# A ViT block with a routed feed-forward: folded key weights, smaller last groups, two-step root, shorter top ten, new engine orders

## The chip, the cores and the metric

One core of a Trainium2 chip runs the whole program. The metric is device time in microseconds (us), lower is better. The five engines work side by side and meet at semaphores: TensorE (PE, its weight loads PEld), VectorE (DVE), ScalarE (ACT), GpSimd (POOL) and SyncE (SP), which issues most DMAs.

## The reference, cut to what matters

Sixteen pictures of 3 x 96 x 96 become 36 patch rows each; with a class row and one more token row there are 38 rows of 256 numbers per picture, 608 in all.

```
h = concat(cls_tok, concat(class_token, patches(x) @ W_lin.T + b_lin) + position)
h = h + attention(layernorm(h))
h = h + ffn(layernorm(h))

attention: 16 heads of 16 numbers, q = xh Wq^T / 4, k = xh Wk^T / 4, v = xh Wv^T, causal softmax, @ Wu.T + bu
ffn: scores = softmax(x @ router_w.T) over 8 experts; in each picture each expert takes
     its best 10 of the 38 rows, computes gelu(rows @ w1 + b1) @ w2 + b2, times the score,
     and adds the result to the rows it was taken from
```

## The kernel before, in words

*Tiling.* Rows are worked in groups of three pictures (114 rows, `GB` = 3); the sixth group has one picture (38 rows). Attention is worked in eight pairs of pictures. All arithmetic is in 32 bits but for the causal mask and the slot numbers. Each engine has one hand-written order of instructions and a helper for each step; semaphores carry the dependences, so the order of the calls in an engine's block is the schedule. All products on TensorE go through one helper, line 913.

*First half.* `patches(g)` forms the rows of a group in 6 steps; `add_rows`, `row_stats`, `mean_var`, `var_eps` (VectorE, L514 to L535) give the variance; `first_rstd` (ScalarE, logarithm and exponential, L328, L330) a first inverse root; `newton_square`, `newton_factor`, `newton_apply` (VectorE, L541 to L552) one Newton step; `normalise` (L565) the rows `xn`, written with the numbers of the heads in another order in the first norm. SyncE copies them as values into `vz` by 32 small DMAs (L238). `transpose_rows` and `take_xnT` bring the transposed rows to SBUF; `project_q` and `project_k` multiply them by the query and key weights, for units of one, one, two and two groups; `take_q` copies queries, `spread_k` writes the keys four times, each time with other heads zeroed (`km`), two of four on VectorE for the first two units and else on ScalarE.

*Pairs.* For pair p: `scores` (mask products and eight key-query products, into one pair of PSUM banks), `subtract_max` (VectorE, L593 maximum and L598 subtraction), `weights` (ScalarE exponential, L387), `weight_sums` and `weight_factors` (VectorE, L605, L612), `divide_weights` (GpSimd, L290), `transpose_weights`, `take_pT`, `weigh_values`, `take_yT`, and for a whole group `attention_out`, whose sum with the residual (GpSimd `residual`, L284) starts the second norm. On TensorE the order of a pair in the middle of the stage is

```
            scores(4)
            weigh_values(2)
            attention_out(0)
            keep_warm_pt(6, 3)
            transpose_weights(3)

            scores(5)
```

`keep_warm(n, bank)` issues n products of the identity with itself whose result nobody reads; 62 of them are in the program.

*Second half.* `route` gives router logits of a group. Routing runs in two sets, groups 0 to 2 and 3 to 5 (`SETS`): softmax, `spread_router` (scores of a picture and expert on one partition), ten VectorE steps for the best ten (`best_eight` to `slot_numbers`, with comparison to the tenth value and two running counts so that equal values are taken in order), `spread_slots`, `slots_back`, `select`, and on TensorE `gather`. The first layer of expert 0 is computed for the first nine pictures (`SLOTS_A`) before and between the steps of the second set, and for the other seven with expert 1. Then the experts alternate, first layer (`chunk1`, 8 chunks of 128 hidden units, gelu on ScalarE, L485) and second layer (`layer2`), with weights loaded four experts ahead. The results are transposed, weighted by the gates (`transpose_gates` prepared these ahead of expert 1) and added to the rows; six stores end the program.

## Time and profile before

| what | value |
|---|---|
| time of the runs | 179.35 us median of 3 (179.07 to 182.2) |
| profiled execution | 177.29 us, span 175.4 us, mean granted TensorE clock 0.961 |
| TensorE matmul / weight load busy | 162.5 us (93%) / 143.6 us (82%) |
| VectorE, ScalarE, GpSimd busy | 73.1, 62.4, 23.2 us |

The span runs from the first to the last instruction; the time outside it is the difference to the profiled execution's time. Granted clock is in parts of full speed. Busy shares are averages over stages with different limits.

### The profile page before, as it was taken

What the parts mean: (1) busy time and instruction counts of PE and PEld (TensorE: products, weight loads), DVE (VectorE), ACT (ScalarE), POOL (GpSimd) and SP (SyncE); (2) the same over time, 40 slices, a digit from 0 to 9 for tenths busy, and PEclk for the clock granted to TensorE, in tenths of its full rate; (3) what the DMA queues carried; (4) which work ended last, traced back from release to release, by engine and by line L of the source; (5) the groups of instructions that cost most, each with busy time, mean ns of one, the idle gap of its engine ahead of it and who ended that gap; (6) DMA issues with size and microseconds to landing.
All of it is one profiled execution on the core that took longest, in us unless ns stands there. A gap on an engine that the chain in (4) does not pass through costs nothing.

```text
span 175.4 us, 3712 instructions
## 1 busy us (share of the span) xinstructions
PE 162.5 (93%) x1500; PEld 143.6 (82%) x1500; DVE 73.1 (42%) x246; ACT 62.4 (36%) x168; POOL 23.2 (13%) x30
## 2 busy tenths in 40 slices
PE   6797898999899999969999999999999999999980
PEld 4485776688688896969979999999999899999950
DVE  0166993893977854943641020202025520202250
ACT  0124454737434532135315607070704207070030
POOL 8351044042221120210110000000000000000000
PEclk9999999999999999995579999999999999999996
DMA  5990375717993000000000158493936000000012
GB/s 161 399 326 23 69 245 222 253 42 227 428 419 146 4 0 4 0 2 0 0 0 4 21 219 314 168 331 148 331 151 239 0 4 0 0 0 4 0 50 94
DMA packets 6832, 22.11 MB, mean 126 GB/s; under 512 B 1024, under 2 KB 3488, under 8 KB 4768
## 3 DMA queue, kind: packets, MB, share of 16 engines
q1 hardware_dynamic: 5952, 20.64, 32.6%
q10 hardware_dynamic: 864, 1.24, 2.0%
q8 instruction: 12, 0.20, 0.4%
q14 instruction: 4, 0.03, 0.1%
HBM read 20.64 MB, written 0.62 MB: 121 GB/s over the span
## 4 chain that ended last, share of the span: by engine, by line
PE 82%; DVE 8%; DMA 4%; issue 2%; ACT 1%; SPq 1%; DVEq 0%; ACTq 0%
PE psum L913 82%; DMA xps<-xp_dram 4%; DVE km L587 1%; DVE pr L598 1%; DVE mx L593 1%; DVE xn L565 1%; SPq L223 1%; DVE stat L525 1%; ACT tokT L397 1%; DVE nt L541 0%; ACT km L358 0%; DVE h L519 0%; DVE rstd L552 0%; DVE nt L547 0%; DVE lall L716 0%
## 5 line engine op out<-in xcount | busy, mean ns | idle before, releaser
L913 PE MATMUL psum<-tokT,w1s 128*128 128x160 f32 (+2 forms) x288 | 42.9, 306 | 1.4 <-ACT tokT L397 1.4
L485 ACT ACTIVATE km<-psum,b1s 128x160 f32<-128x160 f32 (+2 forms) x72 | 27.1, 379 | 45.2 <-PE psum L913 40.8
L913 PEld LDWEIGHTS psum<-tokT,w1s 128*128 128x128 f32 x288 | 40.7, 201 | 1.7 <-issue 1.5
L913 PE MATMUL psum<-km,w2s 128*128 128x160 f32 x256 | 36.1, 300 | 0.0
L913 PEld LDWEIGHTS psum<-km,w2s 128*128 128x128 f32 x256 | 35.1, 190 | 0.5 <-issue 0.4
L881 DVE TENSOR_SCALAR xps<-psum,b2s 128x150 f32<-128x150 f32 x16 | 6.0, 373 | 56.7 <-PE psum L913 56.7
L913 PE MATMUL psum<-wls,xps 128*114 128x256 f32 (+1 forms) x72 | 17.9, 386 | 1.5 <-DMA xps<-xp_dram 1.5
L913 PEld LDWEIGHTS psum<-wls,xps 128*114 128x114 f32 (+1 forms) x72 | 11.2, 167 | 6.2 <-DMA xps<-xp_dram 2.6
L913 PE MATMUL psum<-const 128*128 128x128 f32 x124 | 15.9, 280 | 0.0
L913 PEld LDWEIGHTS psum<-const 128*128 128x128 f32 x124 | 14.7, 192 | 0.2
L290 POOL TENSOR_TENSOR pr<-pr,wrec 128x608 f32<-128x608 f32 x8 | 9.7, 1208 | 33.3 <-DVE wrec L612 33.3
L593 DVE TENSOR_REDUCE mx<-psum 128x16 f32<-128x608 f32 x8 | 6.2, 777 | 5.0 <-PE psum L913 5.0
L387 ACT ACTIVATE pr<-pr 128x608 f32<-128x608 f32 x8 | 5.7, 710 | 5.8 <-DVE pr L598 5.8
L335 ACT ACTIVATE xnT<-psum 128x228 f32<-128x228 f32 (+1 forms) x12 | 4.0, 338 | 8.6 <-PE psum L913 8.5
L371 ACT ACTIVATE pT<-psum 76x608 f32<-76x608 f32 x8 | 5.3, 669 | 4.9 <-PE psum L913 4.8
L913 PEld LDWEIGHTS psum<-pT,vz 76*32 76x32 f32 x256 | 5.0, 158 | 2.5 <-issue 2.1
L328 ACT ACTIVATE lnv<-ve 114x1 f32<-114x1 f32 (+1 forms) x12 | 2.4, 204 | 12.2 <-DVE ve L535 12.2
L913 PE MATMUL psum<-pT,vz 76*32 76x38 f32 x256 | 6.1, 236 | 0.7 <-issue 0.7
L913 PE MATMUL psum<-shared,xn 114*128 114x240 f32 (+1 forms) x24 | 6.7, 428 | 0.0
L598 DVE TENSOR_TENSOR pr<-psum,mx 128x608 f32<-128x608 f32 x8 | 6.3, 792 | 0.7
L913 PE MATMUL psum<-wc,yT 128*114 128x256 f32 (+1 forms) x24 | 6.5, 394 | 0.2 <-ACT yT L376 0.2
L913 PE MATMUL psum<-wls,vz 120*114 120x256 f32 (+1 forms) x24 | 6.6, 385 | 0.0
(89 smaller groups left out, 173.0 us busy)
## 6 DMA issues: line engine op xcount, KB each, us to landing
w1s<-w_dram SPq DMA_DIRECT2D x8, 1024.0 KB, 6.9
w2s<-w_dram SPq DMA_DIRECT2D x8, 1024.0 KB, 4.8
xps<-xp_dram SPq DMA_DIRECT2D x4, 342.0 KB, 7.8
wls<-wl_dram SPq DMA_DIRECT2D x3, 256.0 KB, 4.6
vz<-xn SPq DMA_DIRECT2D x32, 19.0 KB
out_dram<-hb SPq DMA_DIRECT2D x5, 114.0 KB
xps<-xp_dram ACTq DMA_DIRECT2D x1, 342.0 KB, 4.3
const<-consts_dram ACTq DMA_DIRECT2D x1, 295.5 KB, 6.7
```

Source lines behind the costliest of these rows:

```text
L223: sp.dma_start(wls[:, 2 * i:2 * i + 2, :], wl[:, 2 * i:2 * i + 2, :]).then_inc(in_wl[i], 16)
L290: nc.gpsimd.tensor_tensor(weights, weights, wrec[:, p % 2, :].unsqueeze(2).to_broadcast([128, HEADS, S]), ALU.mult).then_inc(norm_done, 1)
L328: nc.scalar.activation(lnv[0:n, g:g + 1], ve[0:n, g:g + 1], ACT.Ln).then_inc(ln_done, 1)
L335: nc.scalar.activation(xnT[:, :, g * GT:g * GT + n], bank[T_BANK[norm][g]][:, 0:2 * n].rearrange("p (c t) -> p c t", c=2), ACT.Copy).then_ ...
L371: nc.scalar.activation(pT[0:2 * S, p % 2, :, :], psum[0:2 * S, PT0:PT0 + 2, 0:DOUBLES * S], ACT.Copy).then_inc(pt_done, 1)
L387: nc.scalar.activation(pr[:, p % 2, :, :, :], pr[:, p % 2, :, :, :], ACT.Exp).then_inc(exp_done, 1)
L397: nc.scalar.activation(tokT[:, :, :, g * GB * CAP:g * GB * CAP + n], bank[GATHER_BANK[g]][:, 0:2 * E * n].rearrange("p (c e s) -> p c e s" ...
L485: nc.scalar.activation(gT[:, e % 2, c, a:b], bank[F1_BANK[i % 4]][:, 0:b - a], ACT.Gelu, bias=b1s[:, e * NH + c:e * NH + c + 1]).then_inc( ...
L593: nc.vector.tensor_reduce(mx[:, p % 2, :].rearrange("p (f h) -> p f h", f=2), scores_ps, AX.X, ALU.max).then_inc(mx_done, 1)
L598: nc.vector.tensor_tensor(pr[:, p % 2, :, :, :].rearrange("p (f m) c i -> p f (m c) i", f=2), scores_ps, mx[:, p % 2, :].rearrange("p (f h ...
L881: nc.vector.tensor_scalar(yeT[:, c, e // 4, 0:4 * full].rearrange("p (g e s) -> p g e s", g=G - 1, e=4)[:, :, e % 4, :], bank[F2_BANK[c]][ ...
L913: return nc.tensor.matmul(out_, lhsT, rhs, start=start, stop=stop, **kw)
```

## The change: what it does

Groups have 3, 3, 3, 3, 2, 2 pictures, routing sets are groups 0 to 3 and 4 to 5. The query and key weights are multiplied with each other once on the chip (`fold_scores`, `take_wqk`), so that scores are products of the folded keys with the transposed rows themselves; `project_q` and `take_q` are gone, and `project_k` runs for each group. `spread_k` is one VectorE operation for group 0 and four ScalarE copies for each other group. `normalise` writes rows in their plain order, and GpSimd writes the reordered copy `xv` (`value_rows`) that the value DMAs read. The logarithm takes the variance with eps as its bias, GpSimd forms minus half of variance plus eps (`half_variance`), and the Newton step is two VectorE operations. In the top ten, the best eight and then the next two are replaced by -1 and the replaced places are counted. Maximum and subtraction (`row_max`, `subtract_max`) are placed apart. Expert 0 is computed for all pictures at once, after both routing sets. All orders are new; 60 keep-warm products are in the program.

The core of the diff (of VectorE's and ScalarE's new orders only the steps are told here: between the softmax steps of one pair stand those of the next and the norms' steps; on ScalarE the 20 key copies stand singly or in twos between exponentials):

```diff
+PICS = (3, 3, 3, 3, 2, 2)
+FIRST = (0, 3, 6, 9, 12, 14)
+GB = max(PICS)
 GT = GB * S
-G = -(-B // GB)
-GTP = G * GT
+G = len(PICS)
...
+SETS = ((0, 4), (4, 6))
+SET_ROWS = [sum(PICS[a:b]) * E for a, b in SETS]
...
+            def half_variance(g, norm):
+
+                n = rows(g)
+                pool.wait_ge(mv_done[norm], g + 1)
+                if norm == 1:
+                    pool.wait_ge(nt_done[0], g + 1)
+                nc.gpsimd.tensor_scalar(hve[0:n, g:g + 1], mv[0:n, g, 1:2], -0.5, -0.5 * EPS, ALU.mult,
+                                        ALU.add).then_inc(hve_done[norm], 1)
+
+            def value_rows(g):
+
+                n = rows(g)
+                pool.wait_ge(xn_done[0], g + 1)
+                nc.gpsimd.tensor_copy(xv[0:n, g, :].rearrange("p (f o t) -> p f t o", f=2, t=8),
+                                      xn[0:n, g, :].rearrange("p (f t o) -> p f t o", f=2, t=8)).then_inc(xv_done, 1)
...
+            half_variance(0, 0)
+            value_rows(0)
             residual(0)
+            half_variance(1, 0)
+            value_rows(1)
             residual(1)
+            half_variance(2, 0)
+            divide_weights(0)
+            half_variance(3, 0)
+            value_rows(2)
             residual(2)
-            divide_weights(0)
+            value_rows(3)
+            divide_weights(1)
             residual(3)
-            divide_weights(1)
+            half_variance(4, 0)
+            divide_weights(2)
+            value_rows(4)
             residual(4)
-            divide_weights(2)
+            divide_weights(3)
+            half_variance(5, 0)
+            divide_weights(4)
+            value_rows(5)
             residual(5)
-            for p in range(3, PAIRS):
-                divide_weights(p)
+            divide_weights(5)
+            half_variance(0, 1)
+            half_variance(1, 1)
+            divide_weights(6)
+            half_variance(2, 1)
+            divide_weights(7)
+            half_variance(3, 1)
+            half_variance(4, 1)
+            half_variance(5, 1)
...
+            def log_variance(g, norm):
+                n = rows(g)
+                act.wait_ge(mv_done[norm], g + 1)
+                if norm == 0 and g == 0:
+                    act.wait_ge(in_const, 16)
+                nc.scalar.activation(lnv[0:n, g:g + 1], mv[0:n, g, 1:2], ACT.Ln,
+                                     bias=const[0:n, C_EPS:C_EPS + 1]).then_inc(ln_done[norm], 1)
+
             def first_rstd(g, norm):
 
                 n = rows(g)
-                act.wait_ge(ve_done, norm * G + g + 1)
-                nc.scalar.activation(lnv[0:n, g:g + 1], ve[0:n, g:g + 1], ACT.Ln).then_inc(ln_done, 1)
-                act.wait_ge(ln_done, norm * G + g + 1)
-                nc.scalar.activation(r0[0:n, g:g + 1], lnv[0:n, g:g + 1], ACT.Exp, scale=-0.5).then_inc(r0_done, 1)
+                act.wait_ge(ln_done[norm], g + 1)
+                if norm == 1:
+                    act.wait_ge(rstd_done[0], g + 1)
+                nc.scalar.activation(r0[0:n, g:g + 1], lnv[0:n, g:g + 1], ACT.Exp, scale=-0.5).then_inc(r0_done[norm], 1)
...
+            def take_wqk():
+                act.wait_ge(wqk_ps, 1)
+                nc.scalar.activation(bda[:], bank[Y_BANK][:, 0:128], ACT.Copy).then_inc(wqk_done, 1)
+
+            def spread_k(g, m):
+                n = rows(g)
+                if m == 0:
+                    act.wait_ge(k_ps, g + 1)
+                nc.scalar.activation(km[:, :, m, row0(g):row0(g) + n],
+                                     bank[K_BANK[g]][:, 0:2 * n].rearrange("p (c t) -> p c t", c=2),
+                                     ACT.Copy, scale=const[:, C_KM + m:C_KM + m + 1]).then_inc(km_act, 1)
...
+                nc.vector.scalar_tensor_tensor(nt[0:n, g:g + 1], r0[0:n, g:g + 1], hve[0:n, g:g + 1], r0[0:n, g:g + 1],
+                                               ALU.mult, ALU.mult).then_inc(nt_done[norm], 1)
...
+                nc.vector.scalar_tensor_tensor(rstd[0:n, g:g + 1], nt[0:n, g:g + 1], 1.5, r0[0:n, g:g + 1],
+                                               ALU.add, ALU.mult).then_inc(rstd_done[norm], 1)
...
+            def spread_k(g):
+                n = rows(g)
+                dve.wait_ge(k_ps, g + 1)
+                dve.wait_ge(in_const, 16)
+                nc.vector.tensor_tensor(
+                    km[:, :, :, row0(g):row0(g) + n],
+                    bank[K_BANK[g]][:, 0:2 * n].rearrange("p (c t) -> p c t", c=2).unsqueeze(2).to_broadcast(
+                        [128, 2, 4, n]),
+                    const[:, C_KM:C_KM + 4].unsqueeze(1).unsqueeze(3).to_broadcast([128, 2, 4, n]),
+                    ALU.mult).then_inc(km_dve, 1)
...
+            def keep_two(k):
+                dve.wait_ge(topk_done[k], 3)
+                nc.vector.memset(top[r, k, 1, CAP - 8:8], 2.0).then_inc(topk_done[k], 1)
+            def without_best_ten(k):
+                dve.wait_ge(topk_done[k], 4)
+                nc.vector.match_replace(rv3[r, k, :], top[r, k, 1, :], rv2[r, k, :], -1.0).then_inc(topk_done[k], 1)
+            def picks(k):
+                dve.wait_ge(topk_done[k], 5)
+                nc.vector.tensor_scalar(picked[r, k, :], rv3[r, k, :], 0.0, None, ALU.is_lt).then_inc(topk_done[k], 1)
...
+            def fold_scores():
+                pe.wait_ge(in_bd, 16)
+                mm(bank[Y_BANK][:, 0:128], bds[:, 1, :], bds[:, 0, :]).then_inc(wqk_ps, 1)
...
+            def project_k(g):
+                n = rows(g)
+                pe.wait_ge(xnt_done[0], g + 1)
+                if g == 0:
+                    pe.wait_ge(wqk_done, 1)
+                if g == 2:
+                    pe.wait_ge(h_done[0], 4)
+                if g == 5:
+                    pe.wait_ge(km_act, 16)
+                    last = mm(bank[K_BANK[g]][:, c * n:c * n + n], bda[:], xnT[:, c, row0(g):row0(g) + n])
+                last.then_inc(k_ps, 1)
...
```

TensorE's new order, up to the second layer of expert 0 (lines that are taken out are left out here):

```diff
             patches(1)
+            fold_scores()
+            patches(2, range(0, 1))
             transpose_rows(0, 0)
+            patches(2, range(1, 2))
             project_k(0)
+            patches(2, range(2, 6))
+            patches(3, range(0, 1))
+            scores(0)
+            patches(3, range(1, 2))
             transpose_rows(1, 0)
+            patches(3, range(2, 4))
             project_k(1)
+            patches(3, range(4, 6))
+            patches(4, range(0, 2))
+            fold_values()
+            scores(1)
+            patches(4, range(2, 4))
             transpose_rows(2, 0)
             transpose_weights(0)
+            patches(4, range(4, 5))
+            project_k(2)
+            scores(2)
             transpose_rows(3, 0)
+            patches(4, range(5, 6))
             weigh_values(0)
+            project_k(3)
+            patches(5, range(0, 2))
+            scores(3)
             transpose_weights(1)
+            patches(5, range(2, 5))
+            weigh_values(1)
+            scores(4)
+            transpose_weights(2)
+            patches(5, range(5, 6))
             transpose_rows(4, 0)
+            attention_out(0)
+            project_k(4)
+            weigh_values(2)
+            scores(5)
+            transpose_weights(3)
+            attention_out(1)
+            weigh_values(3)
+            scores(6)
             transpose_rows(5, 0)
             transpose_weights(4)
+            keep_warm_pt(3, 5)
+            project_k(5)
+            weigh_values(4)
+            keep_warm_pt(3, 5)
+            scores(7)
+            transpose_weights(5)
+            attention_out(2)
+            weigh_values(5)
+            keep_warm_pt(3, 6)
+            transpose_weights(6)
+            weigh_values(6)
+            keep_warm_pt(4, 7)
+            attention_out(3)
+            attention_out(4)
+            transpose_weights(7)
+            keep_warm(4, S0)
             transpose_rows(0, 1)
+            transpose_rows(1, 1)
+            transpose_rows(2, 1)
+            weigh_values(7)
             route(0)
             route(1)
             route(2)
+            keep_warm(4, S0)
+            attention_out(5)
+            transpose_rows(3, 1)
+            transpose_rows(4, 1)
+            keep_warm(3, S0)
+            route(3)
+            route(4)
             keep_warm(8, S0)
+            transpose_rows(5, 1)
+            keep_warm(3, S0)
+            route(5)
+            keep_warm(3, S0)
             spread_router(0)
+            keep_warm(8, S0)
+            spread_router(1)
             keep_warm(10, S0)
             slots_back(0)
+            keep_warm(4, S0 + 1)
             gather(0)
             gather(1)
             gather(2)
             slots_back(1)
             gather(3)
             gather(4)
             gather(5)
+            pe.wait_ge(in_w1[0], 16)
             pe.wait_ge(gather_act, 3)
             pe.wait_ge(gather_dve, 3)
             for c in range(NH):
+                chunk1(0, c)
+            pe.wait_ge(in_w1[1], 16)
+            transpose_gates(0)
+            for c in range(2):
+                chunk1(1, c)
+            transpose_gates(1)
+            for c in range(2, 4):
+                chunk1(1, c)
+            transpose_gates(2)
+            for c in range(4, NH):
+                chunk1(1, c)
```

## Rows read from the trace of the kernel before

**Rows 1.** The chain that ended last, page, shares of the span by engine:

```profile
PE 82%; DVE 8%; DMA 4%; issue 2%; ACT 1%; SPq 1%; DVEq 0%; ACTq 0%
```

**Rows 2.** Windows by stage: length, busy PE, PEld, DVE, ACT, POOL, PEclk, DMA share, GB/s:

```profile
16.30:55.50 39.20, 37.12 (x550) 29.34 (x550) 29.67 (x77) 20.82 (x52) 10.02 (x10) 1.00 0.63 229
55.50:78.70 23.20, 21.50 (x279) 18.64 (x278) 15.18 (x65) 7.45 (x27) 4.18 (x5) 1.00 0.01 2
78.70:92.00 13.30, 13.30 (x65) 11.62 (x65) 6.49 (x31) 4.32 (x10) 1.41 (x3) 0.62 0.00 0
92.00:100.06 8.06, 8.06 (x65) 7.95 (x64) 0.88 (x6) 5.29 (x15) 0.00 (x0) 1.00 0.01 2
100.06:170.60 70.54, 69.93 (x497) 66.98 (x496) 15.38 (x50) 21.00 (x55) 0.00 (x0) 1.00 0.33 122
170.60:175.40 4.80, 0.00 (x0) 0.00 (x0) 0.00 (x0) 0.00 (x0) 0.00 (x0) 0.63 0.30 98
```

**Rows 3.** Windows around the end of the first gathers, same columns:

```profile
77.00:78.00 1.00, 0.26 (x3) 0.17 (x2) 0.36 (x2) 0.70 (x3) 0.00 (x0) 1.00 0.00 0
78.00:79.00 1.00, 0.31 (x3) 0.34 (x4) 0.39 (x3) 0.51 (x2) 0.00 (x0) 1.00 0.00 0
79.50:80.00 0.50, 0.50 (x6) 0.50 (x5) 0.09 (x1) 0.50 (x1) 0.00 (x0) 0.70 0.00 0
```

**Rows 4.** Timeline of TensorE: start us, us, engine, line, operation, count:

```profile
8.68 3.71 PE L913 MATMUL psum<-wls,xps 128*114 128x256 f32 x16 [0.53 <-DMA xps<-xp_dram]
...
13.29 1.04 PE L913 MATMUL psum<-xnT,bds 128*128 128x114 f32 x8
...
41.38 0.72 PE L913 MATMUL psum<-pT,vz 76*32 76x38 f32 x32
42.02 1.12 PE L913 MATMUL psum<-wc,yT 128*114 128x256 f32 x4
42.98 1.50 PE L913 MATMUL psum<-const 128*128 128x128 f32 x12
44.41 0.50 PE L913 MATMUL psum<-const,pr 38*76 38x38 f32 x16
44.84 0.32 PE L913 MATMUL psum<-constb 38*64 38x304 bf16 x4
44.99 0.69 PE L913 MATMUL psum<-km,qT 64*64 64x152 f32 x16
...
73.60 1.80 PE L913 MATMUL psum<-shared,xn 114*128 114x240 f32 x8
```

**Rows 5.** Groups of instructions by form: count, then busy us, mean ns:

```profile
L290 POOL TENSOR_TENSOR pr<-pr,wrec 128x608 f32<-128x608 f32 x8 | 9.7, 1208 | 33.3 <-DVE wrec L612 33.3
...
L598 DVE TENSOR_TENSOR pr<-psum,mx 128x608 f32<-128x608 f32 x8 | 6.3, 792 | 0.7
L593 DVE TENSOR_REDUCE mx<-psum 128x16 f32<-128x608 f32 x8 | 6.2, 777 | 5.0 <-PE psum L913 5.0
...
L387 ACT ACTIVATE pr<-pr 128x608 f32<-128x608 f32 x8 | 5.7, 710 | 5.8 <-DVE pr L598 5.8
...
L913 PE MATMUL psum<-const,xn 114*128 114x114 f32 x20 | 3.9, 275 | 1.1 <-DVE xn L565 1.1
...
L913 PE MATMUL psum<-rws,xnT 128*114 128x8 f32 x24 | 3.2, 242 | 0.0
```

**Rows 6.** Groups as before, and the line of the square: minimum, median, maximum ns:

```profile
L284 POOL TENSOR_TENSOR hb<-h,bus 114x256 f32<-114x256 f32 x5 | 3.6, 728 | 5.4 <-DVE h L514 3.6 <-DMA bus<-bu_dram 1.8
...
L519 DVE TENSOR_TENSOR h<-psum,hb 114x256 f32<-114x256 f32 x5 | 2.1, 420 | 4.0 <-PE psum L913 4.0
...
L535 DVE TENSOR_SCALAR ve<-mv 114x1 f32<-114x1 f32 x10 | 1.5, 151 | 0.3
...
L541 DVE SCALAR_TENSOR_TENSOR nt<-r,ve x12: 200/210/566, 10.0 to 73.1; 114x1 f32<-114x1 f32 x10, 38x1 f32<-38x1 f32 x2
```

**Rows 7.** Groups as before: a dense expert's first layer:

```profile
L913 PE MATMUL psum<-tokT,w1s 128*128 128x160 f32 x224 | 34.3, 301 | 0.0
```

More of the change, by code:

```diff
@@ L265, in _ @@
                 sp.wait_ge(ob_done, G + g + 1)
[L266 removed]
+                sp.dma_start(out[row0(g):row0(g) + rows(g), :], ob[0:rows(g), g, :]).then_inc(stored, 16)
             sp.wait_ge(stored, 16 * G)
@@ L441, in _ @@
+            spread_k(4, 2)
+            spread_k(4, 3)
+            take_pT(3)
+            log_variance(5, 0)
+            first_rstd(5, 0)
+            weights(5)
+            take_yT(3)
+            take_xnT(5, 0)
+            take_pT(4)
+            spread_k(5, 0)
+            spread_k(5, 1)
+            spread_k(5, 2)
+            weights(6)
+            spread_k(5, 3)
+            take_yT(4)
+            log_variance(0, 1)
             first_rstd(0, 1)
-            take_yT(3)
-            weights(5)
```

823 lines of the change are left out of this document (328 added, 495 removed).

## The prediction

> **What bounds the kernel now.** I read the chain of waits first, then the time by stages, then single stretches. The chain [rows 1] names TensorE for 82% of the span, but that share mixes stages with different limits. The stages [rows 2]: attention for pairs 0 to 6 (16.3 to 55.5 us), last pair, second norm and first routing set (to 78.7), expert 0 for nine pictures mixed with the second routing set (to 92.0), the rest of expert 0 and expert 1 (to 100.06), the dense experts (to 170.6), the store. From 92.0 on TensorE never rests and nothing else sets the end. Before it TensorE also looks full, 37.12 of 39.2 us, but part is padding: 28 of the 62 keep-warm products are issued before scores of pair 7, each about 0.25 us [rows 4], 7 us. What paces that stage is the order: a pair's weight transposes stand between two score blocks, so scores of pair p+1 wait for the division of pair p-1, at the end of a chain of maximum, subtraction, exponential, sum, reciprocal and division (0.78, 0.79, 0.71, 0.78 again, 0.25 and 1.21 us [rows 5]; the reciprocal's 0.25 is an estimate from its size beside the small operations of [rows 6]). Then the routing: TensorE idles most of 77 to 79 us, and between 79.5 and 80 its granted clock goes to the lower of its two levels, 1.2 instead of 2.4 GHz [rows 3]. The mean of 0.62 over the 13.3 us after 78.7 [rows 2] means (1 - 0.62)/0.5 x 13.3 = 10.1 us at half clock, at most 5.05 us lost. So three things can give way: the pair's period, the routing detour, the low clock.
>
> **The change, part by part.** The point to find is T, the moment from which TensorE runs experts without rest (92.0 now). I price TensorE's new order from unit durations, because the new order puts one more pair between a division and the transposes that need it, and maximum, subtraction, sum, reciprocal and exponential of one pair (0.78 + 0.79 + 0.78 + 0.25 + 0.71 = 3.3 us, [rows 5]) then run under TensorE's work for another, of about 4 us.
>
> *Start.* The first normalised rows come 0.5 us earlier: the step that adds eps and the factor step go (0.15 us each [rows 6], plus hand-overs), and the row order is plain. Keys of group 0 become one VectorE operation of 912 elements in place of four of 228 on two engines: between 0.8 (VectorE's two now) and 1.2 us (0.79 x 912/608 [rows 5]); I take 1.1, nearest to the tensor-tensor row. The query projection and copy that preceded it go. The one extra product that folds the weights is 128 columns, one keep-warm, 0.25 us, behind patches 1 that wait for their load anyway. Scores 0 issue at about 15.3 instead of 16.3 (bounds 14.8 to 16.0).
>
> *Scores 0 to scores 7.* Unit prices from [rows 4]: a patch step 3.71/8 = 0.46 less drain, 0.44; a projection of one group 0.52 (0.36 for two pictures); weighing values 0.64 (41.38 to 42.02); output product 0.9; keep-warm 0.25; weight transposes 0.43 (44.41 to 44.84); scores 0.84 (44.84 to the end of their last products); row transposes 3.9/10 = 0.39 [rows 5]. The new list between those points: 7 scores 5.9, 17 patch steps 7.5, 5 row transposes 1.95, 5 key projections 2.3, value fold 0.8 (four records of 256 columns, as an output product has), 5 weight transposes 2.15, 5 weighings 3.2, 2 outputs 1.8, 6 keep-warms 1.5: 27.1 us. Gone against now: 22 keep-warms (5.5), the query projections (as many records as the key projections had, some 2.6), outputs that moved behind scores 7. I add the 2.1 us of idle that this window has now [rows 2]. Scores 7 then issue at 15.3 + 29.2 = 44.5, now near 55.5.
>
> Do the other engines keep up? ScalarE loses four query copies and gains 20 key copies in exchange for its 12 and VectorE's 4: about even, 20.82 us busy in 39.2 now [rows 2]. VectorE loses 12 x 2 steps of 0.15 us and four key copies. GpSimd gains 12 half variances and six value copies. Their price is not in the trace: a value copy lies between 0.42 (VectorE's pass over as many elements) and 0.73 (GpSimd's two-input one [rows 6]), a half variance between 0.1 and 0.73 as it is one column; I take 0.7 and 0.3, near GpSimd's row, in all 8 us beside 10.02 of 39.2 busy. Cover: a half variance runs beside the two ScalarE steps that give the first root, so it costs nothing if GpSimd is free; where it stands behind a division (1.21 us) VectorE's square waits, and behind that square all VectorE work of the next pair. Value copies delay the value DMAs by 0.7 us; SyncE has 32 of these and the weight loads queued behind them, all wanted several microseconds later; nothing is added to the path.
>
> [Rows 6] show what GpSimd traffic does to VectorE: the square takes 0.21 us in the middle and 0.57 at worst, and the same residual-like addition takes 0.73 us on GpSimd against 0.42 on VectorE. The Trainium skill, page "GPSIMD Engine Reference", section "Engine selection", says elementwise work belongs on VectorE, GpSimd being about 2x slower for two inputs, and its "Specifications" has the SBUF interface shared with VectorE. The ratio here, 1.7, agrees roughly.
>
> *Scores 7 to T.* Until output 5: scores 0.84, 3 weight transposes 1.3, 3 outputs (2 to 4) 2.7, 3 weighings 1.9, 15 keep-warms 3.75, 3 row transposes 1.2, 3 router products 1.5 (3.2/6 = 0.53 each with drain [rows 5]): 13.2, plus the 1.7 us of idle of 55.5 to 78.7 [rows 2]. From output 5: 0.9, 39 keep-warms 9.75, 3 transposes 1.2, 3 router products 1.5, spreading and slots 1.6 (estimate, like router products), gathers 4 x 0.9 [rows 4] and 2 x 0.6, hand-over of the last copy 0.6: 20.35. The routing chain on VectorE runs under those keep-warms; the top ten loses two steps of about 0.2 us for each set, hidden too. T = 44.5 + 14.9 + 20.35 = 79.75.
>
> *From T.* Expert 0 is no longer cut in two, so its nine pictures' part is no longer ahead of T: 16 chunks x 4 records x 34.3/224 us [rows 7] = 9.8, and 12 gate transposes instead of none, 1.4 (a third of a keep-warm each at least, 0.25 at most: 1.0 to 3.0): 11.2 against 8.06. Then 70.54 and 4.80 as now [rows 2]; the last store is 76 rows instead of 38, 0 to 0.5 us. Span 79.75 + 11.2 + 70.54 + 4.8 = 166.3 against 175.4. The profiled execution took 177.29, 1.89 more than its span, and the median of the runs, 179.35, is 2.06 above that. Carried over: 166.3 + 1.89 + 2.06 = 170.2 us.
>
> **The rivals.**
> *The clock falls once more* (174.5). For it: padding is placed by hand, thin instructions fill the routing, and after the last gather TensorE waits 0.6 us. Against: the idle 1.4 us ahead of the present fall [rows 3] has no like in the new order. Price up to 5.05 us; part would fall on padding, so 4.3: 174.5.
> *GpSimd becomes what the norms wait for* (173). The page named above would lead here. As a mechanism: 12 half variances and six copies at 0.73 each are 13 us more in its queue, and collisions of 0.36 us (0.57 - 0.21) at up to 8 of 12 squares are 2.9 us on VectorE. Against: GpSimd is idle three quarters of the attention window [rows 2]. 170.2 + 2.9 = 173.
> *The order doesn't shorten the pairs* (179.4). Copies of keys stand between exponentials in ScalarE's queue; if each holds back the softmax, seven pairs go on taking 39.2 us instead of 29.2: 180.2, less the 0.8 us that the fewer small steps of the second norm save. Against: ScalarE is busy just over half the window.
> *Slower* (185). The removed padding, 22 products, lets the clock fall in the attention stage itself, around scores 4, where row and weight transposes and 38-column products fill TensorE. Each stretch like the present one costs up to 5.05 us; 182.9 (2% slower) needs 12.7 us, so it decides from the third stretch: 170.2 + 3 x 5.05 = 185. Against: TensorE's list there is nearly gapless, and the 2.1 us of idle that this stage has now left its clock at 1.00 [rows 2].
>
> **How the numbers follow.** Forecast (167 to 173.5) 0.62, clock 0.16, GpSimd 0.09, no shortening 0.08, slower 0.05. Predicted 170.2. The low end: the start at 14.8, and waits of 1 us instead of 3.8 give 166.9, taken as 166.5; the high end takes in the clock and GpSimd, 176, and leaves the last two out. A measurement of this kernel tells 2%, 3.6 us, from no change: faster means under 175.8. Forecast, GpSimd and most of the clock rival lie there: 0.85; within 2%: 0.10; slower: 0.05.
>
> **What would show it.** Scores 7 issue at 44 to 46 us; keep-warms before it 1.5 us in all; the granted clock at 1.00 up to the first expert product; that product at 78 to 82; from there to the end 86 to 87 us. I am wrong if the clock row dips, if VectorE's squares wait for GpSimd, if ScalarE's exponentials start late behind key copies, or if the transposes among the first chunks hold up the gelus, which starts with a table load.

## The result

The changed kernel takes 0.9238 of the time of the kernel before, 95% interval 0.9209 to 0.9268: some 165.5 us against 179.2. Its four runs took 165.36, 165.61, 168.42 and 168.59 us (median 167.01); the upper two, at a mean granted clock of 0.966 against 0.988 and 0.989, are left out of the ratio, as are such executions of the kernel before. The profiled execution took 165.36 us, its span is 163.5. The forecast was 170.2 (166.5 to 176): right in sign, and 13.7 us came where 9.15 were forecast, so the time lies 1 us under the low end.

The kernel after by stage, the same columns as [rows 2]: first rows, scores 0 to scores 7, to the output product of pair 5, to T, expert 0, the dense experts, the store.

```profile
8.64:16.88 8.24, 8.22 (x40) 6.28 (x39) 4.67 (x13) 1.56 (x6) 2.25 (x6) 1.00 0.56 193
16.88:46.17 29.29, 27.43 (x471) 20.33 (x470) 25.44 (x57) 19.02 (x52) 14.74 (x22) 1.00 0.43 134
46.17:59.91 13.74, 12.70 (x224) 10.78 (x225) 9.23 (x30) 6.53 (x24) 3.10 (x5) 1.00 0.90 375
59.91:77.99 18.08, 17.40 (x145) 16.24 (x143) 11.17 (x49) 3.73 (x13) 3.40 (x7) 1.00 0.00 1
77.99:88.34 10.35, 10.16 (x76) 9.90 (x77) 2.32 (x12) 6.82 (x16) 0.00 (x0) 1.00 0.30 103
88.34:158.34 70.00, 69.39 (x498) 67.11 (x496) 15.39 (x50) 21.10 (x56) 0.00 (x0) 1.00 0.28 108
158.34:163.50 5.16, 0.00 (x0) 0.00 (x0) 0.00 (x1) 0.00 (x0) 0.00 (x0) 0.63 0.28 94
```

The granted clock stands at 1.00, that is 2.4 GHz, in each stage before the store; before, expert 0 ran at a mean of 0.62 [rows 2]. From scores 0 (16.65 before, 16.88 after) to the end of the span it is 158.75 us before and 146.62 after, 12.13 less. Of these 9.54 come from the pairs: scores 0 to scores 7 is 38.83 us before (to 55.48) and 29.29 after. Another 2.41 come from scores 7 to layer 2 of expert 0, the point from which both programs run the same chunks: 44.58 before (to 100.06), 42.17 after. The dense experts and the store give 0.18.

The page of the kernel after, the granted clock in 40 slices and the chain by engine (against [rows 1]):

```profile
PEclk9999999999999999999999999999999999999995
...
PE 76%; DVE 9%; ACT 5%; issue 4%; DMA 3%; DVEq 0%; ACTq 0%
```

TensorE still sets the end, but a smaller share of it: ScalarE goes from 1% to 5% of the chain. What the share hides is in the timeline of TensorE: start, us, line, operation, count, and in brackets the idle time just before and what ended it. From scores 6 on, then the routing:

```profile
40.20 0.32 PE L935 MATMUL psum<-constb 38*64 38x304 bf16 x4
...
42.82 0.94 PE L935 MATMUL psum<-const 128*128 128x128 f32 x6 [0.76 <-ACT pT L399]
...
46.17 0.32 PE L935 MATMUL psum<-constb 38*64 38x304 bf16 x4 [0.49 <-ACT km L386]
...
51.47 0.73 PE L935 MATMUL psum<-pT,vz 76*32 76x38 f32 x32 [1.04 <-ACT yT L404]
...
61.82 0.75 PE L935 MATMUL psum<-rws,xnT 128*114 128x8 f32 x8
62.42 2.03 PE L935 MATMUL psum<-const 128*128 128x128 f32 x16
64.29 0.30 PE L935 MATMUL psum<-const,xn 76*128 76x76 f32 x2
64.43 0.88 PE L935 MATMUL psum<-const 128*128 128x128 f32 x6
65.14 0.38 PE L935 MATMUL psum<-rws,xnT 128*76 128x8 f32 x4
65.37 0.91 PE L935 MATMUL psum<-const 128*128 128x128 f32 x6
...
77.99 2.41 PE L935 MATMUL psum<-tokT,w1s 128*128 128x160 f32 x16 [0.68 <-DVE tokT L757]
```

The longer waits of the pairs are now for ScalarE's copies (0.76, 0.49, 1.04 us). In the trace of before, too, no wait of TensorE between scores 0 and scores 7 ends with a division: they are 0.56 and 0.45 us for ScalarE's copies, 0.22 for normalised rows and 0.70 that no engine ends. The row from 62.42 is padding, eight keep-warm products of two records each. Read a price from start to start: 64.29 - 62.42 = 1.87 us for eight, 0.23 each. The duration in the row, 2.03, holds the drain too, and so does that of a router product: the row at 65.14 says 0.38, the next one begins 0.23 later.

### The profile page after: what moved, and what is told of

Its sections match the earlier page's. It is cut to its first block, busy times and chain, and to the rows that moved or that the text cites. A ratio compares the mean times of both kernels' runs of the same rounds, so it can differ in the third digit from the quotient of the medians.

```text
span 163.5 us, 3604 instructions
## 1 busy us (share of the span) xinstructions
PE 151.6 (93%) x1458; PEld 135.1 (83%) x1458; DVE 68.5 (42%) x211; ACT 60.0 (37%) x165; POOL 28.5 (17%) x47
## 4 chain that ended last, share of the span: by engine, by line
PE 76%; DVE 9%; ACT 5%; issue 4%; DMA 3%; DVEq 0%; ACTq 0%
PE psum L935 76%; DMA xps<-xp_dram 3%; DVE hb L914 2%; ACT km L386 2%; DVE mx L618 1%; DVE nt L577 1%; ACT pr L416 1%; ACT pT L399 1%; ACT L531 1%; DVE rstd L583 1%; DVE xn L592 1%; DVE wsum L632 1%; DVE pr L625 1%; DVE stat L565 0%; DVE h L554 0%
## 5 line engine op out<-in xcount | busy, mean ns | idle before, releaser
L531 ACT ACTIVATE km<-psum,b1s 128x160 f32<-128x160 f32 x64 | 24.9, 394 | 40.3 <-PE psum L935 34.2
L935 PE MATMUL psum<-tokT,w1s 128*128 128x160 f32 x256 | 38.0, 300 | 0.9 <-DVE tokT L757 0.7
L935 PEld LDWEIGHTS psum<-tokT,w1s 128*128 128x128 f32 x256 | 35.5, 190 | 1.4 <-issue 0.9
L901 DVE TENSOR_SCALAR xps<-psum,b2s 128x120 f32<-128x120 f32 x16 | 5.5, 343 | 50.5 <-PE psum L935 50.5
L935 PE MATMUL psum<-wls,xps 128*114 128x256 f32 (+1 forms) x72 | 20.2, 419 | 1.2 <-DMA xps<-xp_dram 1.2
L935 PE MATMUL psum<-const 128*128 128x128 f32 x120 | 16.6, 284 | 0.8 <-ACT pT L399 0.8
L935 PEld LDWEIGHTS psum<-wls,xps 128*114 128x114 f32 (+1 forms) x72 | 12.5, 188 | 5.2 <-DMA xps<-xp_dram 1.9
L386 ACT ACTIVATE km<-psum,const 128x228 f32<-128x228 f32 (+1 forms) x20 | 7.6, 425 | 2.7 <-PE psum L935 2.7
L632 DVE TENSOR_REDUCE wsum<-pr 128x16 f32<-128x608 f32 x8 | 6.2, 779 | 2.6 <-ACT pr L416 2.6
L554 DVE TENSOR_TENSOR h<-psum,add_a 114x256 f32<-114x256 f32 (+1 forms) x6 | 2.5, 416 | 9.1 <-PE psum L935 9.1
```

What stands on the lines that cost most here:

```text
L386: nc.scalar.activation(km[:, :, m, row0(g):row0(g) + n], bank[K_BANK[g]][:, 0:2 * n].rearrange("p (c t) -> p c t", c=2), ACT.Copy, scale=c ...
L531: nc.scalar.activation(gT[:, e % 2, c, :], bank[F1_BANK[i % 4]][:, 0:SLOTS], ACT.Gelu, bias=b1s[:, e * NH + c:e * NH + c + 1]).then_inc(ge ...
L632: nc.vector.tensor_reduce(wsum[:, p % 2, :], pr[:, p % 2, :, :, :].rearrange("p t f i -> p (t f) i"), AX.X, ALU.add).then_inc(wsum_done, 1)
L901: nc.vector.tensor_scalar(yeT[:, c, e // 4, 0:4 * full].rearrange("p (g e s) -> p g e s", g=4, e=4)[:, :, e % 4, :], bank[F2_BANK[c]][:, 0 ...
L935: return nc.tensor.matmul(out_, lhsT, rhs, start=start, stop=stop, **kw)
```

## The experiments

No experiment changes the outputs; where one adds work, its result is overwritten or not read. "Scores 0 to T" is measured in each profile from the first product of scores 0 to the first product of the expert run without rest: 75.35 us before, 61.11 after. That stretch leaves out the start and the end, which makes it sharper than the whole time. Ratios are to the kernel before, run beside each version; it took 177.6 to 178.8 us at the mean there, 179.1 in the result, so a loss or a gain can come out 1 to 2 us apart by times and by ratios.

**What paces the pairs.** Four runs. The order alone, undone: weight transposes go one place forward, ahead of the next scores, as the kernel before had them.

```
-            scores(3)
             transpose_weights(1)
+            scores(3)
...
-            scores(7)
             transpose_weights(5)
+            scores(7)
```

The same is done at scores 4, 5 and 6.

> The changed kernel with the weight transposes of pairs 1 to 5 moved ahead of the next pair's scores, on TensorE alone; no work is added. If the extra pair of slack is what the new order gave, each pair waits for a division again: 1 us per pair, scores 7 at 50 to 52 instead of 46.2 us, the time 4 to 6 us longer. If less work on TensorE is what shortened the stage, under 1 us.

169.8 us (168.84 to 170.85), ratio 0.9573 [0.9497, 0.965]: some 4 us lost by the times, 6 by the ratios. By stretch, this kernel, columns as before, and its three longest waits among the pairs:

```profile
17.04:41.89 24.85, 23.53 (x399) 17.05 (x398) 21.53 (x47) 16.13 (x43) 11.90 (x17) 1.00 0.44 148
41.89:46.00 4.11, 2.96 (x35) 2.55 (x32) 3.71 (x10) 0.97 (x2) 1.99 (x3) 0.80 0.08 22
46.00:49.31 3.31, 3.31 (x58) 2.80 (x58) 1.16 (x3) 2.58 (x9) 0.84 (x3) 0.50 0.93 318
49.31:58.00 8.69, 7.65 (x122) 5.81 (x120) 4.18 (x13) 3.02 (x8) 2.61 (x3) 0.70 1.01 427
```

```profile
33.96 0.50 PE L935 MATMUL psum<-const,pr 38*76 38x38 f32 x16 [0.27 <-POOL pr L300]
...
41.46 0.50 PE L935 MATMUL psum<-const,pr 38*76 38x38 f32 x16 [0.68 <-POOL pr L300]
...
44.16 1.51 PE L935 MATMUL psum<-const 128*128 128x128 f32 x6 [1.15 <-ACT pT L399]
```

Scores 0 to scores 6 takes 24.85 us against 23.32 (16.88 to 40.20), 1.53 more, but 0.43 of it is the transposes of pair 4, which now lie inside the stretch. The four moved steps in it cost 1.10 us, and 0.95 of that are two waits for a division (0.27 and 0.68). So the wait for the division is there, at some 0.3 us per pair and not 1. The rest of the loss, 65.80 - 61.11 - 1.10 = 3.6 us from scores 6 to T, comes with a clock that goes to 0.50 behind a rest of 1.15 us and stays low for some 10 us. That the moved steps brought this fall is not shown: the changed kernel rests 0.76 us at the same place, and in the trace of the version with less padding (below), which is the same program up to there, the clock falls behind it too. All four runs of this version have a mean granted clock of 0.938 to 0.969, so the moved steps may make the fall likelier.

The padding alone, taken from the kernel before: its 28 keep-warm products ahead of scores 7 go.

```
-            keep_warm_pt(10, 2)
-            keep_warm_pt(6, 3)
-            keep_warm_pt(6, 4)
-            keep_warm_pt(6, 5)
```

> The kernel before without the 28 keep-warm products ahead of scores 7 (7 us of TensorE). If its pairs are paced by the order (transposes between two score blocks), scores 7 stay near 55.5 us, at most 1.5 us earlier, and the time stays within 1.5 us, or gets longer by up to 5 us for each stretch in which the clock falls. If TensorE's work paces them, scores 7 come 5 to 7 us earlier and the time falls by as much.

Ratio 1.0032 [0.9955, 1.011]: 7 us of products gone, nothing gained. Waits and the clock of this kernel, timeline and windows:

```profile
38.43 0.33 PE L913 MATMUL psum<-const,xn 38*128 38x38 f32 x2 [2.65 <-DVE xn L565]
...
47.75 0.49 PE L913 MATMUL psum<-const,pr 38*76 38x38 f32 x16 [0.27 <-POOL pr L290]
49.72 0.64 PE L913 MATMUL psum<-const,xn 114*128 114x114 f32 x2 [1.48 <-DVE xn L565]
...
54.55 0.64 PE L913 MATMUL psum<-const,xn 114*128 114x114 f32 x2 [0.54 <-DVE xn L565]
```

```profile
34.28:44.64 10.36, 7.71 (x151) 6.26 (x150) 6.21 (x15) 5.20 (x14) 3.09 (x3) 0.84 0.45 164
44.64:56.83 12.19, 9.68 (x157) 6.87 (x153) 9.20 (x25) 5.76 (x15) 2.41 (x2) 0.67 0.76 317
```

TensorE now idles 2.65, 1.48 and 0.54 us for normalised rows and 0.27 us for a division, and behind the first of these waits its clock is low. What the padding had covered was VectorE's chain to the normalised rows far more than the division. Scores 0 to scores 7 takes 40.42 us, 1.6 more than with the padding. What part of that is clock can be bounded: (1 - 0.84)/0.5 x 10.36 + (1 - 0.67)/0.5 x 12.19 = 11.4 us at half clock, at most 5.7 lost, so at full clock this list takes 34.7 us or more, still 5.4 over the new kernel's 29.29. So if the clock had held, up to 4.1 of the 7 us could have been gained. The old order's padding filled waits, and without it the clock fell; taking it out alone gained nothing.

The other way about: 22 keep-warm products, as many as the change removed, go back into the new order, near the places that they had.

```
             scores(4)
+            keep_warm_pt(6, 2)
             transpose_weights(2)
...
             scores(5)
+            keep_warm_pt(6, 3)
             transpose_weights(3)
...
+            keep_warm_pt(6, 4)
             transpose_weights(4)
-            keep_warm_pt(3, 5)
+            keep_warm_pt(7, 5)
```

> The changed kernel with 22 keep-warm products (0.24 us each, 5.3 us) put back among its pairs 2 to 4, so that the pairs' stage has as many as before. If each microsecond of TensorE in the new order counts, as the query products did for two thirds of theirs, scores 7 come 3.5 to 5.3 us later and the time grows by as much; if the new order has slack, under 1.5 us.

171.42 us (171.03 to 172.2), ratio 0.9628 [0.9535, 0.9722]: 6 to 7 us lost. This kernel's stretches of scores 4 to 5, 5 to 6, 6 to 7 and behind:

```profile
32.97:38.36 5.39, 5.39 (x97) 4.56 (x92) 4.49 (x11) 2.63 (x6) 2.76 (x4) 1.00 0.67 209
38.36:42.81 4.45, 4.45 (x91) 3.56 (x86) 2.75 (x8) 2.70 (x8) 1.39 (x2) 1.00 0.09 32
42.81:50.74 7.93, 6.69 (x112) 5.90 (x107) 4.39 (x11) 3.32 (x11) 2.83 (x5) 1.00 0.45 159
50.74:63.00 12.26, 11.21 (x172) 9.25 (x172) 7.66 (x24) 4.43 (x14) 3.09 (x5) 0.86 0.80 336
```

Scores 4 to 5 goes from 3.87 to 5.39, 5 to 6 from 2.90 to 4.45, 6 to 7 from 5.97 to 7.93: 5.03 us for 22 products, 0.23 each, their whole start-to-start price at a clock of 1.00. TensorE's list paces the new order there. (Another 1.5 us is lost behind scores 7, at 0.86.)

The query projection's work back: each key projection is issued twice, the first into the same bank, where the second overwrites it.

```
             for c in range(2):
+                mm(bank[K_BANK[g]][:, c * n:c * n + n], bds[:, 0, :], xnT[:, c, row0(g):row0(g) + n])
+            for c in range(2):
                 last = mm(bank[K_BANK[g]][:, c * n:c * n + n], bda[:], xnT[:, c, row0(g):row0(g) + n])
```

> The changed kernel with every key projection issued twice (the first with the query weights, result overwritten): the TensorE work of the query projections is back, 2.7 us, and nothing else. If TensorE's list paces the new attention stage, scores 7 come about 2 us later (five of the six lie before them, three between scores 0 and 3) and the time is 1.5 to 2.5 us longer. If VectorE and ScalarE pace it, the products fall into waits: under 0.7 us.

Ratio 0.9393 [0.9302, 0.9483]. Scores 0 to scores 7 grows from 29.29 to 31.12 us, 1.83, and scores 0 to T from 61.11 to 62.94, the same 1.83. Five of the six added projections lie in that stretch, 2.20 us from start to start (the sixth, 0.54, lies ahead of scores 0): five sixths are paid. The waits for ScalarE are as long as before (0.76, 0.50, 1.04); what is gone are the changed kernel's waits of 0.21 and 0.23 us for VectorE at 26.45 and 41.28.

Together, by these prices the 9.54 us of the pairs are 5.03 of padding, 1.83 of query projections, 1.10 of order, and 1.58 that no run prices alone. Prices taken one at a time from the new kernel need not add up. Nor is all of it saved: some steps only moved behind scores 7 (the weight transposes of pair 5, the output product of group 2, two row transposes and a router product, 2.4 us in the trace of before), and 20 keep-warm products came in there, so that the padding fell from 62 to 60 in all.

**What the low clock was worth.** In the kernel before, six keep-warm products are issued in the rest that comes ahead of the fall, behind a wait that is there already.

```
             pe.wait_ge(h_done, 2 * G)
+            keep_warm(6, 4)
```

> The kernel before with six more keep-warm products, 1.5 us, in the idle stretch ahead of the first expert product. If that stretch is what lets the clock fall, the granted clock stays at 1.00 from 78 to 92 us and the time falls by 4 to 5 us, a third or more of what the change gave. If the fall comes from the thin products before it, the clock falls as before and the time changes by less than 1 us, or grows by up to 1.

175.24 us (174.92 to 176.55), ratio 0.9895 [0.982, 0.997]. This kernel's windows from scores 7 on:

```profile
56.98:80.02 23.04, 22.77 (x290) 19.97 (x290) 15.02 (x64) 7.43 (x27) 4.18 (x5) 1.00 0.01 2
80.02:89.83 9.81, 8.90 (x67) 7.54 (x66) 6.54 (x31) 4.21 (x10) 1.41 (x3) 1.00 0.00 0
```

The same work that took 13.30 us at 0.62 [rows 2] takes 9.81 at 1.00; scores 0 to the end is 155.27 us against 158.75, so 3.5 us was the price of the fall in these traces, not 4 to 5. The timed runs show less, 1.9 us by the ratio (0.5 to 3.2). This profile began 1.48 us late, which scores 0 to the end leaves out; that the timed runs began late as well would explain the gap, but no trace shows it. One line would have given more than a fourth of the 12.13 us by the traces, and a seventh of the gain by the ratios.

With the fall out of the way, scores 7 to layer 2 takes 40.94 us in this kernel (56.98 to 97.92) and 42.17 in the changed one. That is no price of the new routing: the changed kernel has 54 keep-warm products in this stretch against 40 here (14 x 0.23 = 3.2 us), and the 2.4 us of moved steps. The undivided expert 0 is the cheaper one: the first layers of experts 0 and 1 take TensorE 9.31 us in the changed kernel, and 11.99 here (80.02 to 81.91, 82.46 to 84.47 and 89.83 to 97.92).

The longest rest in the changed kernel ahead of T, 1.04 us at 51.47, is filled in the same way: four keep-warms, behind a wait for the subtraction of the last pair, ahead of the weighing of pair 6, in place of the four behind it.

```
+            pe.wait_ge(sub_done, PAIRS)
+            keep_warm(4, S0)
             weigh_values(6)
-            keep_warm_pt(4, 7)
```

> The changed kernel with four keep-warm products moved from behind the weighing of pair 6 to ahead of it, into a wait of 1.04 us for a ScalarE copy. If the waits of pairs 4 to 6 (0.76, 0.49 and 1.04 us) are what lets the clock fall around 53 us in some executions, the granted clock stays at 1.00 there in the profile and the slowest runs come down from 168.5 towards 165.5 us; the fastest change by under 0.5 us. If the fall there has another cause, nothing changes.

164.67 us (163.96 to 167.55), ratio 0.9187 [0.9142, 0.9232]; scores 0 to T 60.19, 0.9 less, and the rest is gone. The gain is the rest itself: the clock of the profiled execution after had stood at 1.00 across it. What was expected of the longest runs did not come: the highest is still 167.55 us, at a mean granted clock of 0.958, so filling this rest does not keep the clock up in every execution.

**GpSimd and the small chains.** The half variances go to VectorE, same step, same factor.

```
-                nc.gpsimd.tensor_scalar(hve[...], mv[...], -0.5, -0.5 * EPS, ...)
+                nc.vector.tensor_scalar(hve[...], mv[...], -0.5, -0.5 * EPS, ...)
```

> The changed kernel with the 12 half variances on VectorE instead of GpSimd, 0.15 us each. If handing them to GpSimd shortened the path, the time grows by 0.3 to 1.5 us. If VectorE's wait for GpSimd and the shared access cost as much (the square took up to 0.76 us against 0.22 in the middle), it stays within 0.3 us or falls.

165.96 us (165.54 to 168.05), ratio 0.929 [0.9226, 0.9354]; scores 0 to T 61.37, 0.26 more. It makes no difference that can be told.

Two more dependent VectorE steps in each set's top ten, with results that nothing reads, take the place of those that the change removed.

```
+                nc.vector.tensor_tensor(rv3[r, k, :], cpick[r, k, :], picked[r, k, :], ALU.mult).then_inc(topk_done[k], 1)
+                dve.wait_ge(topk_done[k], 8)
+                nc.vector.tensor_tensor(rv3[r, k, :], cpick[r, k, :], rv3[r, k, :], ALU.mult).then_inc(topk_done[k], 1)
```

> The changed kernel with two more dependent VectorE steps in each set's top ten, as many as the old rule had more (about 0.4 us per set; their results are unused). If keep-warm products cover this chain, the time stays within 0.5 us; if the chain sets the routing's end, it grows by 0.5 to 1 us.

165.97 us (164.58 to 166.34), ratio 0.9307 [0.9226, 0.9389]; scores 0 to T 78.27 - 16.95 = 61.32 us, 0.2 more. The top ten by two replacements is worth next to nothing in this order: TensorE's padding covers it.

**The start.** Five warm-up products in place of three.

```
-WARM, WARM_UP = 256, 3
+WARM, WARM_UP = 256, 5
```

> The changed kernel with five warm-up products instead of three. Its first ten patch products took 0.39 us each where those of the kernel before took 0.21, though the granted clock is given as 1.00 for both. If TensorE starts at its lower level, a longer warm-up brings scores 0 from 16.9 to about 15.2 and the time down by 1.5 to 2 us. If the first loads set the start, nothing changes, or the start comes up to 0.3 us later.

The first patch products, the kernel after and then this one:

```profile
5.30 7.49 PE L935 MATMUL psum<-wls,xps 128*114 128x256 f32 x24 [1.19 <-DMA xps<-xp_dram]
```

```profile
5.61 5.97 PE L935 MATMUL psum<-wls,xps 128*114 128x256 f32 x24
```

The same 24 records take 1.5 us less, though they begin 0.3 later; scores 0 come at 15.67 instead of 16.88. That the two more products did it is not shown: in the trace of the version with less padding, which has three of them, scores 0 come at 15.50. The whole time, 166.16 us (164.41 to 166.43), ratio 0.9346 [0.9273, 0.9419], shows no gain: between 45 and 55 us its profile has a granted clock of 0.83 at the mean, where the kernel after has 1.00, up to (1 - 0.83)/0.5 x 10/2 = 1.7 us, and scores 0 to T takes 62.78 us, 1.67 more, which takes it back.

**Less padding.** Eleven of the 39 keep-warms around the routing go (8 to 6, 3 to 2, 3 to none, 10 to 5).

```
-            keep_warm(8, S0)
+            keep_warm(6, S0)
             transpose_rows(5, 1)
-            keep_warm(3, S0)
+            keep_warm(2, S0)
             route(5)
-            keep_warm(3, S0)
             spread_router(0)
...
-            keep_warm(10, S0)
+            keep_warm(5, S0)
             slots_back(0)
```

> The changed kernel with 11 of the 34 keep-warm products between output 5 and the slots of set 0 taken out, 2.75 us. The slots were ready 1.5 us and the router's columns 1.6 us before TensorE came to them. If that padding paces the routing, the first expert product comes 2 to 2.7 us earlier, and the time is as much shorter if the clock holds, and up to 5 us longer if it falls. If VectorE's routing chain paces it, under 0.7 us.

163.16 us (161.64 to 163.64), ratio 0.9106 [0.9055, 0.9158]. Output product 5 to T of this kernel:

```profile
59.27:74.98 15.71, 15.04 (x122) 13.79 (x121) 11.17 (x49) 3.72 (x13) 3.40 (x7) 1.00 0.01 2
```

15.71 us against 18.08: 2.37 for eleven products, 0.22 each. So this padding too was on the path, while VectorE's 11.17 us of routing fit in beside it. Scores 0 to T is only 1.63 us shorter in this trace (59.48), as the clock fell among the pairs, where the program is still that of the changed kernel. The rest of 0.76 us, and a window behind it:

```profile
41.43 1.34 PE L935 MATMUL psum<-const 128*128 128x128 f32 x6 [0.76 <-ACT pT L399]
```

```profile
42.00:45.00 3.00, 3.00 (x44) 2.79 (x44) 1.41 (x5) 1.42 (x4) 1.59 (x3) 0.50 0.37 73
```

So the changed kernel's pairs can lose their clock in an execution.

With the bridge of above as well:

> The changed kernel with both edits to its padding: four keep-warm products ahead of the weighing of pair 6, and 11 fewer in the routing. If the two are independent, scores 0 to the first expert product take 58 to 58.5 us instead of 61.1, and the fastest runs lie at 161.5 to 162.5 us. If less padding lets the clock fall in the routing, 2 to 5 us more.

162.56 us (161.22 to 164.82), ratio 0.9109 [0.9032, 0.9185], not to be told from the run before. Its profiled execution, 164.82 us, can't show the sum of the two edits: scores 0 to T is 61.29 us, not 58 to 58.5, with a granted clock of 0.53 from 42 to 53 us, again behind the rest of 0.77 us at 41.54. The fall lies ahead of the padding that was taken out. With bridge, less padding and five warm-up products:

> As the run before, with five warm-up products. If the speed of the first patch products is what spreads the start between 15.5 and 17 us, scores 0 come at 15.7 us in every execution and the runs lie closer together, the fastest at 161 to 162 us; if the longer warm-up only delays the patches when TensorE would have been at speed anyway, the fastest run is up to 0.5 us later.

161.31 us (160.62 to 161.78), ratio 0.9057 [0.9001, 0.9114], the fastest version here, its six runs within 1.2 us. Its stages up to layer 2:

```profile
15.50:44.80 29.30, 27.41 (x470) 20.31 (x469) 25.44 (x57) 18.98 (x52) 14.70 (x22) 1.00 0.41 132
44.80:58.60 13.80, 13.80 (x230) 11.51 (x230) 9.22 (x30) 6.51 (x24) 3.10 (x5) 1.00 0.90 374
58.60:73.34 14.74, 14.07 (x117) 13.10 (x116) 11.16 (x49) 3.72 (x13) 3.39 (x7) 1.00 0.01 2
73.34:83.69 10.35, 10.15 (x76) 9.90 (x77) 2.32 (x12) 6.80 (x16) 0.00 (x0) 1.00 0.28 101
```

Against the kernel after, scores 0 come 1.38 us earlier, and T another 3.27 (57.84 us from scores 0 in place of 61.11), as much as the bridge (0.92) and the padding (2.37) give one at a time. The 1.38 us can't be put down to the warm-up, as three products gave 15.50 too.

## Why the forecast was right in direction and too high

By its own sum, 15.3 + 29.2 + 14.9 + 20.35 + 11.2 + 70.54 + 4.8 + 1.89 + 2.06, term by term:

- *Start, 15.3.* 16.88, 1.58 later, and 0.88 beyond the bounds 14.8 to 16.0. The parts were right (one key operation of 912 elements 1.11 us, taken as 1.1), but this execution's first patches were slow, and the forecast had taken over the start of a profiled execution where they were not. In the trace of the version with less padding, the same program up to there, scores 0 come at 15.50.
- *Scores 0 to scores 7, 29.2.* 29.29; TensorE busy 27.43 (27.1 forecast), idle 1.86 (2.1). Scores 7 at 46.17 instead of 44.5, all of it from the start. This is the heart of the change, and pricing TensorE's new list gave it, but that it fits so closely is in part luck. Start to start, 17 patch steps take 8.1 us (7.5 forecast) and 5 key projections 2.6 (2.3), while 5 row transposes take 1.2 (1.95) and 7 scores 5.5 (5.9); the idle time was carried over from a stage that waited at other places. The reason given beside it, that the order makes scores wait for divisions, was mostly wrong: the run with the order undone prices it at 1.10 of the 9.54 us, and with the old order's padding gone TensorE waits 4.67 us for normalised rows and 0.27 for a division.
- *Scores 7 to output 5, 14.9.* 13.74: 12.70 of work (13.2) and one rest of 1.04 (1.7).
- *Output 5 to T, 20.35.* 18.08. Here the unit prices failed. Start to start, 39 keep-warms take 9.31 us, not 9.75; three row transposes 0.47, not 1.2; three router products 0.83, not 1.5; spreading and slots 1.23, not 1.6. Output product, gathers and hand-over came as priced, 6.24 (6.3).
- *From T, 11.2.* 10.35: the gate transposes 1.04 (the steps at 82.87, 84.36 and 85.86 are 0.39, 0.39 and 0.26), not 1.4, and 16 chunks 9.31, not 9.8, with 0.19 us of idle time in them.
- *Dense experts and store, 75.34.* 75.16.
- *Around the span, 1.89, and carried over, 2.06.* 1.86, and some 0.13 (165.36 to about 165.5).

**The step that failed** is thus the sizes of the terms behind scores 7, "3 transposes 1.2, 3 router products 1.5" and their like: -1.16 - 2.27 - 0.85 us, of which 0.66 is idle time (1.7 carried over, 1.04 measured) and most of the rest unit prices. The transposes and router products were taken from mean durations of rows that hold each short instruction's drain ([rows 5], 275 and 242 ns per record), where the next instruction begins long before: the group of router products shows the same 241 ns after, yet four records of 8 columns pass in 0.23 us. (The row transposes of the pairs had the same error; there it was hidden by others.) The carry-over of 2.06 us was the other, by -1.93. It treated the gap between one profiled execution and the median as a constant of the program. Part of that gap may be the start: the patches of the kernel before show both rates, 8.86 us for the first 28 records in the run with the bridge, where scores 0 come at 18.13, 1.48 later than in the trace that the forecast was made from. That the timed runs of before began in that way is argued, not shown, as they have no trace. With the late start of the trace after (+1.58) the two nearly cancel, -0.35. All together -1.16 - 2.27 - 0.85 - 0.35, and -0.1 from the small terms, make the -4.7 us. The low end failed with it: it varied the start and the waits, and held unit prices and carry-over fixed.

Groups of the kernel after, count, busy us, mean ns and the idle time ahead of them; its line of the square with minimum, median and maximum; and lines of VectorE's and GpSimd's timelines, put side by side:

```profile
L300 POOL TENSOR_TENSOR pr<-pr,wrec 128x608 f32<-128x608 f32 x8 | 9.7, 1209 | 8.8 <-DVE wrec L639 8.7
...
L287 POOL COPY xv<-xn 114x256 f32<-114x256 f32 x4 | 2.6, 659 | 5.0 <-DVE xn L592 4.9
...
L935 PE MATMUL psum<-rws,xnT 128*114 128x8 f32 x16 | 1.8, 241 | 0.0
...
L280 POOL TENSOR_SCALAR hve<-mv 114x1 f32<-114x1 f32 x8 | 1.8, 222 | 9.9 <-DVE mv L570 9.6
...
L609 DVE TENSOR_TENSOR km<-psum,const 128x912 f32<-128x912 f32 x1 | 1.1, 1110 | 0.9 <-PE psum L935 0.9
```

```profile
L577 DVE SCALAR_TENSOR_TENSOR nt<-r,hve x12: 125/218/755, 11.9 to 62.9; 114x1 f32<-114x1 f32 x8, 76x1 f32<-76x1 f32 x4
```

```profile
22.65 1.21 POOL L300 TENSOR_TENSOR pr<-pr,wrec 128x608 f32<-128x608 f32 x1 [2.20 <-DVE wrec L639]
22.87 1.01 DVE L583 SCALAR_TENSOR_TENSOR rstd<-nt,r 114x1 f32<-114x1 f32 x1
...
24.94 0.76 DVE L577 SCALAR_TENSOR_TENSOR nt<-r,hve 114x1 f32<-114x1 f32 x1
24.96 0.72 POOL L294 TENSOR_TENSOR hb<-h,bus 114x256 f32<-114x256 f32 x1
```

- *GpSimd as the bound:* it did not come. A half variance is 0.22 us (0.3 taken), a value copy 0.66 (0.7 taken), and GpSimd's idle time ahead of the divisions, 33.3 us in [rows 5], is 8.8 and still ends with VectorE's reciprocal: the engine is busier, not late. The collisions did come, and near their price: three of the 12 squares take 0.65 to 0.76 us in place of 0.21, and two of the 12 steps behind them (`newton_apply`) 0.57 and 1.01 in place of 0.16, each of the five beside a division or a residual sum on GpSimd. That is 2.7 us on VectorE, where the rival had 2.9. Little of it reached TensorE, whose waits for VectorE among the pairs are 0.17, 0.21 and 0.23 us. With the half variances on VectorE the squares are as long (265 and 430 ns at the mean for their two sizes, against 270 and 432), so it is not these that hold them up. The Trainium skill, page "GPSIMD Engine Reference", section "Engine selection", puts elementwise steps on VectorE and calls GpSimd about 2x slower for two inputs and roughly at line rate for one. A half variance, which has one input, took 0.22 us on GpSimd and 0.15 on VectorE; moving it back gained nothing.
- *The clock falls once more:* not in the profiled execution of the changed kernel. But in the traces of the two versions with less padding, which are the same program up to there, it falls at 42 us among the pairs, a place that the forecast had not given for this rival, for some 3 us in one and 10 in the other.
- *No shortening of the pairs:* excluded by 29.29 us.
- *Slower, the clock falling in the attention stage:* none of the changed kernel's runs is slower than before; the falls at 42 us are of this kind, but one stretch each. It is what removing the padding did to the old order, where 11.4 us passed at half clock.
- *The top ten's two steps at nothing:* shown, by the run that puts two back.

## What to carry to other kernels

Before padding or a reordering is priced, ask whether TensorE's own list or a wait paces the stage: in the order that waited, removing the products gained nothing, as waits and a low clock took their place (28 removed, ratio 1.003), and they cost their full 0.23 us each in the one that did not (22 put back, 5.03 us; 11 more taken out, 2.37 us). Count the padding over the whole program: here 22 products left the pairs and 20 came in behind them. Price short instructions from start to start, not from their own duration, and don't carry the gap between one profiled execution and a median over as a constant without looking whether the two began alike. When a change removes a low-clock stretch as a side effect, price the one-line bridge that removes it alone; here it was 3.5 of 12 us by the traces. And before two versions of a stretch are compared, count what was moved into it or out of it.

## What the runs showed of the hardware

- TensorE's first patch products ran at two rates in different executions of programs that are alike up to there, while the granted clock of the stretch read 1.00 in both: 24 records in 7.49 us in the kernel after, and in 2.96 and 2.85 us (12 each, with a wait for a load between) in the version with less padding. Scores 0 came between 15.50 and 17.04 us with three warm-up products, at 15.67 and 15.50 in the two kernels with five.
- The same rest is followed by a low clock in some executions and not in others. Behind the rest of 0.76 us at some 42 us the granted clock stayed at 1.00 in the kernel after and went to 0.50 in both versions with less padding. Behind the rest of 1.04 us at 51.47 it stayed at 1.00 in the kernel after, and behind the same rest at 50.29 it went to 0.50 in the version with five warm-up products (52 to 54 us). What decides is open.
- Small VectorE steps beside a division or a residual sum on GpSimd took up to 0.76 us in place of 0.21, and up to 1.01 in place of 0.16.
- Padding at 2.4 GHz is cheap by the piece, 0.23 us, but the changed kernel still had 39 pieces between output 5 and T, 9.31 us or more than half of the stage. How many of the 28 that are left could go before the clock falls wasn't tried.
